# Five turns of the unit matrix between the vectors' turn, their spread and the first fold

**Trace summary.** How to read it: one execution, slowest core, us unless ns; L and a number is a source line. 1 busy time by engine, 2 the same in 40 slices (tenths; PEclk the granted TensorE clock), 3 DMA queues, 4 the chain that set the end, 5 groups by cost and what they waited for, 6 DMA issues and landing times.

```text
span 77.1 us, 1343 instructions; the slowest of 8 cores (74.7 to 77.1 us)
## 1 busy us (share of the span) xinstructions
PE 70.2 (91%) x455; PEld 60.2 (78%) x455; DVE 55.3 (72%) x158; ACT 42.8 (55%) x73; POOL 44.7 (58%) x57
## 2 busy tenths in 40 slices
PE   2874999999999999999999999999999999999930
PEld 2562555556869997999999878869999998999920
DVE  0017576893688999899748889763979979999430
ACT  2303303662999803899991999998498052340000
POOL 4023538649898999959999999999940000000000
PEclk9999999999999999999999999999999999999999
DMA  0799999999999758999996000000000000001544
GB/s 0 228 252 259 271 239 301 350 362 323 265 289 340 319 91 344 314 285 290 298 318 245 7 4 0 0 0 0 0 0 0 9 0 0 0 0 64 176 124 126
DMA packets 4191, 12.51 MB, mean 162 GB/s; under 512 B 477, under 2 KB 1527, under 8 KB 3799
## 3 DMA queue, kind: packets, MB, share of 16 engines
q1 hardware_dynamic: 4144, 12.40, 52.6%
q10 hardware_dynamic: 39, 0.01, 0.1%
HBM read 11.49 MB, written 0.92 MB: 161 GB/s over the span
## 4 chain that ended last, share of the span: by engine, by line
PE 58%; DVE 19%; ACT 10%; DMA 4%; issue 4%; DVEq 0%
PE ps L315 15%; PE ps L291 8%; PE ps L293 8%; PE ps L292 8%; DMA vec_rows<-in_vecs 4%; PE ps L449 4%; PE ps L450 4%; PE ps L451 4%; DVE z_stats L744 4%; ACT xt_hi L535 3%; DVE top L759 3%; ACT rt_hi L543 2%; DVE p_sum L792 1%; DVE a_lo L658 1%; PE ps L304 1%
## 5 line engine op out<-in xcount | busy, mean ns | idle before, releaser
L315 PE MATMUL ps<-wkc,wkq 128*128 128x385 f32 x32 | 13.2, 575 | 1.0 <-ACT wkc L525 1.0
L315 PEld LDWEIGHTS ps<-wkc,wkq 128*128 128x128 f32 x32 | 7.1, 229 | 6.3 <-issue 3.5
L982 POOL TENSOR_TENSOR rt_lo<-raw_t,rt_hi 128x750 fp32r<-128x750 f32 x6 | 10.9, 1834 | 1.6 <-ACT rt_hi L543 1.6
L987 POOL TENSOR_TENSOR z_lo<-z,z_hi 125x384 fp32r<-125x384 f32 x12 | 11.7, 1041 | 0.0
L449 PE MATMUL ps<-pt_hi,z_hi 125*128 125x224 f32 x36 | 10.2, 284 | 0.0
L291 PE MATMUL ps<-g_hi,rt_hi 128*125 128x224 f32 x36 | 10.0, 279 | 0.1
L450 PE MATMUL ps<-pt_lo,z_hi 125*128 125x224 f32 x36 | 9.9, 275 | 0.0
L451 PE MATMUL ps<-pt_hi,z_lo 125*128 125x224 f32 x36 | 9.8, 273 | 0.0
L292 PE MATMUL ps<-g_lo,rt_hi 128*125 128x224 f32 x36 | 9.8, 272 | 0.0
L293 PE MATMUL ps<-g_hi,rt_lo 128*125 128x224 f32 x36 | 9.8, 272 | 0.0
L993 POOL TENSOR_TENSOR wvd_lo<-wvd,wvd_hi 128x512 fp32r<-128x512 f32 (+1 forms) x8 | 9.0, 1162 | 1.0 <-ACT wvd_hi L562 1.0
(11 more groups left out here) (112 smaller groups left out, 183.5 us busy)
## 6 DMA issues: line engine op xcount, KB each, us to landing
z<-in_ctx SPq DMA_DIRECT2D x2, 1152.0 KB, 19.0
raw_t<-in_ctx_cols SPq DMA_DIRECT2D x6, 375.0 KB, 15.8
wkq<-in_wkq SPq DMA_DIRECT2D x4, 448.0 KB, 8.1
wvd<-in_wvd SPq DMA_DIRECT2D x4, 448.0 KB, 6.2
wd_rows<-in_wd_rows SPq DMA_DIRECT2D x1, 1024.0 KB, 11.7
x<-in_x SPq DMA_DIRECT2D x2, 448.0 KB, 9.6
x_cols<-in_x_cols SPq DMA_DIRECT2D x1, 896.0 KB, 10.8
out<-x_cols SPq DMA_DIRECT2D x8, 112.0 KB, 2.9
```

Source lines behind the costliest of these rows:

```text
L315: last = nc.tensor.matmul(into, wkq[:, e, at:at + P], wkc[:, e, 0:KD + 1], start=start, stop=stop)
L982: nc.gpsimd.tensor_tensor(rt_lo[b][:, k, :], raw_t[b][:, k, :], rt_hi[b][:, k, :].bitcast(F32), ALU.subtract).then_inc(rt_split, 1)
L987: nc.gpsimd.tensor_tensor(z_lo[b][0:MK, j, :], z[b][0:MK, j, :], z_hi[b][0:MK, j, :].bitcast(F32), ALU.subtract).then_inc(z_split[b], 1)
```

**Old kernel.**

| what | value |
|---|---|
| time, median of 3 runs | 79.25 us (79.17 to 79.83) |
| profiled execution's own time | 78.95 us |
| span of that execution, slowest core (core 3) | 77.1 us |
| spans of cores 0 to 7 | 76.2, 75.9, 75.4, 77.1, 75.3, 76.8, 76.4, 74.7 us |
| PE busy / DVE busy / ACT busy / POOL busy | 91% / 72% / 55% / 58% |
| granted TensorE clock of cores 0 to 7 | 0.996, 0.995, 1.0, 1.0, 0.996, 1.0, 1.0, 1.0 |
| PE idle on core 3 before the vectors' turn, before their spread, before the first fold | 0.64, 0.28, 1.01 us |
| what ended these three | the DMA of the vectors, their copy by DVE, `wkc` by ACT |

**Reference program.**

```python
qn  = layer_norm(x, g_q, be_q)
kvn = layer_norm(ctx, g_kv, be_kv)
q, k, v = qn @ Wq.T + bq, kvn @ Wk.T + bk, kvn @ Wv.T + bv
attn = softmax(q @ k.T, axis=-1)
out = x + (attn @ v) @ Wd.T + bd
```

**Modification.** A helper `keep_busy(n)` turns the unit matrix `n` times into banks 4 and 5, as the first loop did. One such turn is put between the vectors' turn and their spread, and four after the spread, the last two of them behind a wait for VectorE's first scaled chunk (`k_sum_ready`). The eight turns at the start are the same as before.

```diff
+            def keep_busy(n):
+
+                for i in range(n):
+                    nc.tensor.transpose(ps[:, 4 + i % 2, 0:P], ident[:], ident[:])
+
...
             pe.wait_ge(ident_ready, 2)
-            for i in range(WARM_UP):
-                nc.tensor.transpose(ps[:, 4 + i % 2, 0:P], ident[:], ident[:])
+            keep_busy(WARM_UP)
             turn_vecs()
+            keep_busy(1)
             spread_k_rows()
+            keep_busy(2)
+            pe.wait_ge(k_sum_ready, 1)
+            keep_busy(2)
             for e in range(EC - 1):
                 for qc in range(QC):
                     fold_a(e, qc)
```

**Effect.** New time over old: 1.0902, so slower.

| | kernel before | changed kernel |
|---|---|---|
| median | 79.54 us (78.68 to 88.23, 10 executions) | 86.13 us (85.52 to 86.63, 9 executions) |
| ratio | | 1.0902, 95% interval 1.0801 to 1.1004 |
| profiled execution | 78.95 us, slowest span 77.1 us | 85.77 us, slowest span 84.0 us |

The ratio sets the changed kernel's 86 us against the executions of the kernel before near 79 us; four of its ten executions took 86.5 to 88.2 us and are left out of it. The changed kernel is slower, by 9%. Of all 14 of its executions whose cores are on record, 13 took 85.5 to 86.6 us and one took 78.87 us, inside the spread of the kernel before (78.68 to 79.83 us).

The account below looks back on a forecast made before the run. The product of the K-side and Q-side weights was taken as the bound where the change acts. Faster half folds save up to 2.5 us, capped at 0.9 us, 0.8 us reaching the end: 78.4 us expected, range 77.8 to 79.2.

Parts of the forecast that it names:

- The folds bound this stretch, and their pace doubles halfway.: Where the change acts, the product of K-side and Q-side weights sets the time; its weight loads go from 0.64 to 0.32 us apart.
- The turns delay the folds little.: Before the folds, added turns of 0.2 us each fill TensorE's idle gaps; the fold still starts at 7.2 us.
- The fast pace comes some 3 us sooner.: TensorE is busy from 4.1 instead of 7.3 us, so slow half folds turn fast, saving 0.32 us each, up to 2.5 us.
- The data of the last chunk caps the gain at 0.9 us, of which 0.8 us reaches the end.: Last chunk's wkc is ready only at 16.57 us; ScalarE's first copy could move from 18.39 to about 17.5 us.
- The strongest way to the other side: the clock falls back in the idle gaps between chunks, 79.8 us.: Gaps before chunks 2 and 3 slow the last four halves and the turns of x: about 79.8 us; no separate chance given.
- Most of it, 0.8 us, should reach the end.: After the copy, ScalarE, VectorE and TensorE follow in one chain without long load waits, passing on 0.8 of 0.9 us.
- The chance of 0.04 for slower by over 1%: For the whole kernel's time: chance 0.04 of slower by over 1%, beside 0.53 faster by over 1% and 0.43 within 1%.

**Why the prediction was wrong.**

**The main cause.** With the five turns the granted clock of some pairs of cores falls from 1.00 to 0.81, mostly at about 11 to 12 us, and stays there as long as TensorE works. Such cores take 83 to 85 us where the others take 74 to 77 us, and the slowest core sets the time: 86.13 us in place of a forecast 78.4. Where the kernel before kept the clock on all 68 pairs of 17 executions (79.32 us), the changed kernel beside it lost it on 8 of 32 pairs and in five of eight executions (median 85.71 us). With one chunk's folds left out of both kernels, so that only the five turns differ, five of six executions had a fallen pair with the turns and one of ten without (5 of 24 pairs against 1 of 40).

Point by point:

- *The folds bound this stretch, and their pace doubles halfway.* Right: half folds start 0.64 us apart, then 0.32 us.
- *The turns delay the folds little.* Right: on core 3 the first fold starts 3.1 us after the vectors' turn in both kernels (4.13 to 7.23 us before, 3.61 to 6.70 us after).
- *The fast pace comes some 3 us sooner.* Nearly: on average over the eight cores it began at about 8.4 us after 10.5 us, 2.1 us sooner, in one profiled execution of each kernel. The Trainium skill ("TensorE: Matmul & The Clock Gate", Part 1: The HAM clock gate) says that activity releases the clock from 1.2 to 2.4 GHz; by that rule fewer gaps mean an earlier release, and the trace agrees.
- *The data of the last chunk caps the gain at 0.9 us, of which 0.8 us reaches the end.* About right where the clock holds. On a core that stood idle for this data, ScalarE's first copy of the product began 1.01 us after the last chunk was ready (15.76 to 16.77 us); on the slowest core of the kernel before that makes 17.6 us in place of 18.39, a cap of 0.8 us. Three executions with all cores at 0.99 or more took 78.2 to 78.4 us, 1.0 us less than the kernel before beside them (79.32 us); a fourth, in the first measurement, took 78.87 us, where six executions of the kernel before took 78.68 to 79.83 us.
- *The strongest way to the other side: the clock falls back in the idle gaps between chunks, 79.8 us.* This did not happen: after a gap of 1.50 us the next folds stayed at 0.32 us a half. Pauses made by leaving folds out (2.48 to 3.88 us) took the clock to 0.50 on eight cores, but one of 3.67 us on another core did not.
- *"Most of it, 0.8 us, should reach the end."* This is the step that failed. It priced the rest of the kernel at the pace of its profile, as if the full clock were given. The chance of 0.04 for slower by over 1% rested on the same ground: only two levels of the clock were reckoned with, since the profiled execution shows 1.00 from first to last slice. What the runs showed in its place is a third level, 0.81, at which a core needs 83 to 85 us. Four of the ten executions of the kernel before itself took 86.5 to 88.2 us; these four were measured after the forecast was made.

**What the session decides and what the kernel decides.** In two other sessions the kernel before also fell, on 75 of 76 and 76 of 92 pairs, most of them near 16 us. There the changed kernel was not slower (87.80 against 87.77 us, and 86.57 against 87.29 us): where nearly every pair fell anyway, the turns could only bring falls forward. The moment follows the turns: judged by their mean clock, 27 of 40 and 18 of 48 pairs fell near 12 us with the five turns, 16 of 76 and 7 of 92 in the kernel before, and none of 40 and none of 48 with no turns at all. So the loss of 9% is that of sessions in which the kernel before mostly keeps its clock; with the clock lost in both, the change is worth 0 to 1%; with the clock kept in both it gave 1.2%, on three executions.

**What stays open.** That the turns add falls and bring them forward is shown; how they do it is not. The early fast pace is the likely link: with the five turns in place and the second chunk's folds held back, no core of the profiled execution fell before 15.8 us. But two observations speak against it as the whole cause. One pair fell at 10.8 to 11 us with its folds still at the slow pace, and three cores that folded fast from 6.5 to 6.7 us on fell only near 16 us. Two traits of that stretch are in the trace, float32 folds at the full clock and memory traffic (187 to 421 GB/s in windows of 1 us), and neither was varied by itself. Nor is it known what makes one session prone and another not: the same chip, with the same kernel, gave 87.77 us in one and 79.32 us in another.

**What to carry to other kernels.**

Before filling idle time of TensorE to bring its fast pace forward, look at the granted clock of every core in many executions and more than one session, with the old kernel beside it: here 1.0 us was to be had in the folds, and 8 us were lost whenever a pair of cores dropped to 0.81 for the rest of the kernel. When times come in two groups 8 us apart, read the clock of each core first; the groups of instructions will only show everything stretched.

**What the runs showed of the hardware.**

- The fall comes in pairs of cores: 2 and 3 at 0.838 while 0 and 1 of the same die stayed at 1.000. All falls to 0.81 seen in the profiles came between 10.8 and 19.3 us, in the float32 folds or just behind them. Core 0 of the changed kernel passed this stretch at 1.00 and kept it, with TensorE busy for 59.3 of the next 63.6 us.
- Once fallen the clock did not come back: 0.81 from 12.4 us to the last instructions of TensorE at about 81 us.
- At 0.50 and at the start of the kernel half a float32 fold takes 0.64 us, at the fast pace 0.32 us, at 0.81 0.395 us. On the pair that fell from the slow pace the folds went from 0.64 straight to 0.395 us: there the fall made them faster.
- The full clock survived idle gaps of 0.7 to 2.39 us. It went to 0.50 after pauses of 2.48 to 3.88 us on eight cores, but not after one of 3.67 us on a ninth.
